# The last six gathers' rows copied one by one by the sync queue in a graph attention kernel

## The edit

The gathers of tiles 14 and 15 of the chunks 46 and 47, and of the last two tiles of chunk 48 (128 and 32 edges), are no longer issued. The kernel gets the source nodes in a second layout, `src_line`, of which the sync queue loads those of the six tiles into one partition of `normal`, which is free by then. In each step of the loop on the chip the sync queue loads sixteen of them into registers and copies sixteen table rows, each by a DMA of its own, to a table `late` in HBM. Ahead of its other work in the steps 45, 46 and 47 it loads two tiles of `late` into `rows` for the chunk after, and VectorE waits for them beside the gathers. The change is described as 544 rows; by the code it is five tiles of 128 and one of 32, 672 rows, in 42 steps.

```diff
@@ -48,9 +48,10 @@
 BUFS = 3
 QUAD = 4
 RAW = 24
-
-
-def gnn_program(nc, x, src_t, dst_t, dst_runs, half_marks, tile_marks, dst_line, edge, w_src, w_dst, w_edge,
+EACH = 16
+
+
+def gnn_program(nc, x, src_t, src_line, dst_t, dst_runs, half_marks, tile_marks, dst_line, edge, w_src, w_dst, w_edge,
                 a_src, a_dst, a_edge, out, nodes, edges):
     node_tiles = x.shape[0] // P
     groups = node_tiles // NGRP
@@ -67,6 +68,21 @@
     sums = nc.dram_tensor("sums", (wide, G * GC), F32, kind="Internal").ap()
     base = nc.dram_tensor("base", (wide, P), F32, kind="Internal").ap()
     peaks = nc.dram_tensor("peaks", (wide, G), F32, kind="Internal").ap()
+
+
+    last_tile = -(-edges // P) - (chunks - 1) * TILES - 1
+    late_tiles = {chunks - 3: range(TILES - 2, TILES), chunks - 2: range(TILES - 2, TILES),
+                  chunks - 1: range(last_tile - 1, last_tile + 1)}
+    late_from, late_to = BUFS, BUFS * ((chunks - 1) // BUFS - 1)
+    late_rows = late_from * EACH
+    late_home = {}
+    for late_c, some in late_tiles.items():
+        for t in some:
+            held = min(P, edges - (late_c * TILES + t) * P)
+            late_home[late_c, t] = (late_rows, held)
+            late_rows += held
+    assert late_rows <= late_to * EACH
+    late = nc.dram_tensor("late", (late_to * EACH, NROW), F32, kind="Internal").ap()
 
     ctx = ExitStack()
     with ctx:
@@ -194,6 +210,8 @@
         normed = hot[:, :, :, :].rearrange("p q t f -> p (q t f)")[:, 0:NGRP * G * DH].rearrange(
             "p (t g k) -> p t g k", t=NGRP, g=G)
 
+        late_ids = normal[:, :, :, :].rearrange("p b t f -> p (b t f)").bitcast(I32)[0:1, 0:late_to * EACH]
+
         end_buffer = xe[:, (chunks - 3) % BUFS, :, :]
         part_rows, part_own, part_other = (end_buffer[:, 4 * k:4 * k + 4, :] for k in range(3))
         part_divisors = below
@@ -260,6 +278,10 @@
         def gathers(c):
 
             return TILES if not (isinstance(c, int) and c == chunks - 1) else -(-edges // P) - (chunks - 1) * TILES
+
+        def own_gathers(c):
+
+            return late_tiles[c][0] if isinstance(c, int) and c in late_tiles else gathers(c)
 
         def real(c, some):
 
@@ -336,9 +358,14 @@
 
             return max(0, min(TILES, RAW - c * TILES)) if isinstance(c, int) else 0
 
+        def late_count(c):
+
+            return sum(len(some) for d, some in late_tiles.items() if d < c)
+
         def fetched(c, i, q):
 
-            return 16 * (TILES * i + gathers(c) - raw_tiles(q))
+            spared = sum(TILES - own_gathers(d) for d in late_tiles if d < c and d % BUFS == q) if isinstance(c, int) else 0
+            return 16 * (TILES * i - spared + own_gathers(c) - raw_tiles(q))
 
         block = ctx.enter_context(nc.Block())
 
@@ -422,6 +449,10 @@
             load_windows(1, 0, 1)
             load_windows(2, 0, 2)
             load_runs(2, 0, 2)
+            sp.wait_ge(S["n_turned"], len(quads_all))
+            for (c, t), (first, held) in late_home.items():
+                at = (c * TILES + t) * P
+                sp.dma_start(late_ids[0:1, first:first + held], src_line[0:1, at:at + held]).then_inc(S["late_ids_in"], 16)
             sp.dma_start(base_tiles[:, node_tiles, :], zeros[:, 0:P]).then_inc(S["base_out"], 16)
             sp.dma_start(out_tiles[:, node_tiles, :], zeros[:, 0:P]).then_inc(S["fill_out"], 16)
 
@@ -440,10 +471,30 @@
                     hold(S["windows_out"], u * 16)
                     sp.dma_start(out[bass.ds(first, P), :], result[:, s, :]).then_inc(S["windows_out"], 16)
 
+            def fetch_late(c):
+
+                _, from_rows = nc.values_load_multi_w_load_instructions(
+                    late_ids[0:1, bass.ds(c * EACH, EACH)], engines=[mybir.EngineType.SP], min_val=0, max_val=nodes - 1,
+                    skip_runtime_bounds_check_because="source nodes of the edges, as the gathers use them unchecked")
+                for k in range(EACH):
+                    sp.dma_start(late[bass.ds(c * EACH + k, 1), :], table[bass.ds(from_rows[k], 1), :]
+                                 ).then_inc(S["late_out"], 16)
+
+            def load_late(c):
+
+                sp.wait_ge(S["late_out"], 16 * EACH * (late_to - late_from))
+                sp.wait_ge(S["msg_ready"], 2 * (c - BUFS) + 2)
+                wait(sp, S["late_in"], 16 * late_count(c))
+                for t in late_tiles[c]:
+                    first, held = late_home[c, t]
+                    sp.dma_start(rows[0:held, c % BUFS, t, :], late[first:first + held, :]).then_inc(S["late_in"], 16)
+
             def step(c, i, q):
 
                 if isinstance(c, int) and c == 0:
                     return
+                if isinstance(c, int) and c + 1 in late_tiles:
+                    load_late(c + 1)
                 after = ahead(c, i, q, 2)
                 if after:
                     hold(S["z_ready"], c)
@@ -460,6 +511,7 @@
                         store_base(some)
                     return
                 if isinstance(c, int) and c == 2:
+                    sp.wait_ge(S["late_ids_in"], 16 * len(late_home))
                     sp.wait_ge(S["base_out"], 16 * (len(fills) + 1))
                     for n in range(3):
                         load_base(n, 0, n)
@@ -468,6 +520,8 @@
                     hold(S["result_ready"], c - 2)
                     load_base(c, i, q)
                 store_windows(c - 2)
+                if not isinstance(c, int):
+                    fetch_late(c)
 
             over(sp, chunks, BUFS, step)
             firsts = [sp.value_load(hm_i[0:1, 0, u:u + 1], min_val=0, max_val=nodes)
@@ -551,7 +605,7 @@
 
             def step(c, i, q):
                 g_.wait_ge(idx_in[q], 16 * (i + 1))
-                for t in range(raw_tiles(c), gathers(c)):
+                for t in range(raw_tiles(c), own_gathers(c)):
                     if t % HALF == 0:
                         wait(g_, S["msg_ready"], 2 * (c - BUFS) + t // HALF + 1)
                     if t % HALF == 0 or t == raw_tiles(c):
@@ -1164,6 +1218,8 @@
                     v.wait_ge(S["node_rows"], min(cells, node_tiles + (d + 1) * TILES))
                 if raw_tiles(d) < gathers(d):
                     v.wait_ge(gather_sem[q], fetched(d, i, q))
+                if isinstance(d, int) and d in late_tiles:
+                    v.wait_ge(S["late_in"], 16 * late_count(d + 1))
                 v.wait_ge(S["he_ready"], d * len(packs) + len(packs_of(d)))
                 link(v.tensor_reduce(edst_edge, he[:, q, :, ROW:HROW].rearrange("p t (a h) -> p t h a", a=PARTS),
                                      AX.X, ALU.add))
@@ -1397,7 +1453,8 @@
     starts = (np.arange(P) * (edges // P))[:, None]
     dst_line = here[np.maximum(starts - 1 + np.arange(edges // P + 1)[None, :], 0)]
     arrays = {
-        "x": x, "src_t": np.ascontiguousarray(src.reshape(-1, P).T), "dst_t": np.ascontiguousarray(here.reshape(-1, P).T),
+        "x": x, "src_t": np.ascontiguousarray(src.reshape(-1, P).T), "src_line": src[None, :],
+        "dst_t": np.ascontiguousarray(here.reshape(-1, P).T),
         "dst_runs": runs.reshape(chunks, P, 3 * P), "half_marks": np.ascontiguousarray(half_marks),
         "tile_marks": np.ascontiguousarray(tile_marks), "dst_line": dst_line, "edge": edge,
         "w_src": a["L0_gnn_W_src"], "w_dst": a["L0_gnn_W_dst"], "w_edge": a["L0_gnn_W_edge"],
```

More of the change, by code:

```diff
@@ L224, in gnn_program @@
             weights_ready rescale_ready diag_ready factors_ready wt_ready msg_ready
-            agg_done agg_out carried final_link half_result result_ready windows_out part_link part_ready quarter_ready
+            agg_done agg_out carried final_link half_result result_ready windows_out part_link part_ready late_ids_in late_out late_in quarter_ready
             any_fill any_in any_ids any_fetched any_turned any_z any_zt any_spread any_logits any_below any_exps
```

## The program it belongs to

```python
# 6,250 nodes, 100,000 edges sorted by dst, 128 features, 4 heads of 32, one layer
h = jnp.maximum(_layernorm(x, axis=-1), 0.0)
h_src = (X @ W_src.T).reshape(n, H, D)          # X is h
h_dst = (X @ W_dst.T).reshape(n, H, D)
e_src = jnp.einsum('nhd,hd->nh', h_src, attn_src)
e_dst = jnp.einsum('nhd,hd->nh', h_dst, attn_dst)
e = _leaky_relu(e_src[src] + e_dst[dst])
a = _edge_softmax(e, dst, n)                    # softmax over the edges of one dst
m = a[:, :, None] * h_src[src]
h_neigh = jax.ops.segment_sum(m, dst, num_segments=n)
h_edge = (X_edge @ W_edge.T).reshape(-1, H, D)
e_edge = jnp.einsum('ehd,hd->eh', h_edge, attn_edge)
e2 = _leaky_relu(e_edge + e_dst[dst])
a2 = _edge_softmax(e2, dst, n)
h_edge_agg = jax.ops.segment_sum(a2[:, :, None] * h_edge, dst, num_segments=n)
out = x + (h_dst + h_neigh + h_edge_agg).reshape(n, H * D)
```

## The kernel as it stood

| what | us |
|---|---|
| median of 3 runs (lowest, highest) | 1017.58 (1015.97, 1017.61) |
| the profiled execution, its own time | 1016.27 |
| its span | 1014.4 |
| TensorE matmuls busy | 894.2 (88%) |
| VectorE busy | 796.4 (79%) |
| GpSimd busy | 747.4 (74%) |
| ScalarE busy | 347.5 (34%) |
| the gathers of L560, 758 of them | 717.7 busy, 232.0 idle before them |

### Its profile

The page is one execution under the profiler, slowest core; times in us unless marked ns, Lnnn a source line. Parts: engine busy times, 40 slices in busy tenths (PEclk is TensorE's granted clock), DMA queues, the critical chain, the costliest instruction groups (busy, mean ns, idle before and its releaser), DMA issues.

```text
span 1014.4 us, 21888 instructions
## 1 busy us (share of the span) xinstructions
PE 894.2 (88%) x5608; PEld 748.5 (74%) x5608; DVE 796.4 (79%) x2177; ACT 347.5 (34%) x793; POOL 747.4 (74%) x797
## 2 busy tenths in 40 slices
PE   5889899999999988888998899889898988898897
PEld 4787777787877777766776777677677867776686
DVE  7787788888888777867787777777677867777886
ACT  6942233343323323322342333233322322332231
POOL 6777777777777777777777777777777777777770
PEclk9999999999999999999999999999989999999999
DMA  9769454454544444543454454345444544444430
GB/s 260 235 187 323 140 160 133 122 170 117 168 122 135 154 118 125 165 117 115 133 157 116 117 155 135 115 120 161 126 115 127 164 117 117 141 149 115 119 77 20
DMA packets 116188, 143.67 MB, mean 142 GB/s; under 512 B 39872, under 2 KB 97104, under 8 KB 109888
## 3 DMA queue, kind: packets, MB, share of 16 engines
q1 hardware_dynamic: 90704, 88.99, 27.6%
q0 software_dynamic: 25024, 54.35, 20.8%
q10 hardware_dynamic: 432, 0.00, 0.0%
HBM read 126.80 MB, written 16.46 MB: 141 GB/s over the span
## 4 chain that ended last, share of the span: by engine, by line
POOL 50%; issue 19%; PE 16%; DVE 9%; SPq 2%; DMA 1%; ACT 1%; POOLq 0%; DVEq 0%; ACTq 0%
POOL rows L560 48%; PE proj_ps L657 6%; PE agg_ps L708 6%; POOL rows L531 2%; PE turn_ps L645 1%; SPq L432 1%; SPq L431 1%; PE agg_ps L718 1%; DVE msg L1133 1%; DVE msg L1130 1%; DVE wt_ps L1214 1%; DVE run_max L1215 1%; PE agg_ps L628 1%; DVE wt_ps L1181 1%; DVE run_max L1182 1%
## 5 line engine op out<-in xcount | busy, mean ns | idle before, releaser
L560 POOL DMA_INDIRECT rows<-table,idx x758 | 717.7, 947 | 232.0 <-issue 229.8
L708 PE MATMUL agg_ps<-msg,hot_memory 128*128 128x264 f32 x1564 | 412.9, 404 | 0.6 <-DVE xn L1269 0.6
L708 PEld LDWEIGHTS agg_ps<-msg,hot_memory 128*128 128x128 f32 x1564 | 291.5, 199 | 43.7 <-DVE xn L1269 0.8
L657 PE MATMUL proj_ps<-w_edge_t,xe 128*128 128x132 f32 x1564 | 271.2, 310 | 0.2 <-ACT turned L853 0.2
L657 PEld LDWEIGHTS proj_ps<-w_edge_t,xe 128*128 128x128 f32 x1564 | 239.9, 191 | 12.8 <-ACT turned L853 0.5
L853 ACT ACTIVATE turned<-turn_ps 128x512 bf16<-128x512 f32 x196 | 116.7, 596 | 352.2 <-PE turn_ps L645 343.7
L865 ACT ACTIVATE he<-proj_ps 128x432 f32<-128x432 f32 (+1 forms) x293 | 138.6, 490 | 104.4 <-PE proj_ps L658 104.3
L658 PE MATMUL proj_ps<-window,turned 128*128 128x12 bf16 x782 | 133.7, 171 | 0.0
L645 PE MATMUL turn_ps<-ident,hot_memory 128*128 128x128 f32 x782 | 126.2, 285 | 0.0
L1041 DVE TENSOR_TENSOR hot_memory<-wt_ps,rel 128x1024 f32<-128x1024 f32 x98 | 118.9, 1215 | 0.1
L1133 DVE TENSOR_TENSOR msg<-he,wt_ps 128x1024 f32<-128x1024 f32 (+1 forms) x100 | 118.8, 1188 | 0.0
(11 more groups left out here) (137 smaller groups left out, 854.6 us busy)
## 6 DMA issues: line engine op xcount, KB each, us to landing
xe<-edge SPq DMA_DIRECT2D x49, 1024.0 KB
rows<-table,idx POOLq DMA_INDIRECT x758
runs<-dst_runs SPq DMA_DIRECT2D x49, 192.0 KB
base_rows<-base SPq DMA_DIRECT2D x98, 64.0 KB
out<-result SPq DMA_DIRECT2D x94, 64.0 KB
table<-hot_memory SPq DMA_DIRECT2D x12, 272.0 KB
base<-xn SPq DMA_DIRECT2D x3, 1024.0 KB, 10.6
out<-xn SPq DMA_DIRECT2D x3, 1024.0 KB
```

What stands on the lines that cost most here:

```text
L560: g_.indirect_dma_start(out=rows[0:held, q, t, :], out_offset=None, in_=table[:, :], in_offset=bass.IndirectOffsetOnAxis(ap=idx[0:held, id ...
L657: pe.matmul(proj_ps[n % 2][:, o:o + ROW], xe[:, q, t, :], w_edge_t[:, :], start=True, stop=True)
L708: pe.matmul(agg_ps[s][:, 0:G * GC], hot[:, q, t, :], msg[:, t, :, :].rearrange("p g k -> p (g k)"), start=(t == s * HALF), stop=False)
```

## A guess before measuring

Gathers on GpSimd bound the middle (19.97 us a chunk), VectorE and TensorE the end. With 0 to 0.3 us credited for removed gathers and copies just about filling the sync queue's step, it expected 1018 us, between 1014 and 1070.

## On the chip

Run time went up by 35.2%.

| | before | after |
|---|---|---|
| median of 4 runs, us | 1016.8 | 1374.39 (1373.54 to 1375.58) |
| ratio, 95% interval | | 1.3518 [1.3494, 1.3541] |
| span of the profiled execution, us | 1014.4 | 1372.8 |

The kernel is 357.6 us slower. Where the experiments are set against 1016.6 us, that is the median of thirteen runs of the kernel before.

The account below looks back on a forecast made before the run.

Parts of the forecast that it names:

- Its rival: Loop steps: at 0.7 us a row or more the sync queue needs over 21.5 us, about 1070 us; slower: 0.40.
- What bounds the kernel: Middle: gathers set the pace, 19.97 us a chunk; the sync queue is on no chain, some 10.5 us free.
- What six gathers are worth: After 931.77 us: six gathers removed, 7.5 us of GpSimd, 0 to 0.3 us credited, TensorE being as late.
- What one copy costs: Sync queue in the loop: 0.55 to 0.7 us a row with two changing addresses, 9 to 11 us a step.
- What the rest of the step costs: Sync queue's existing work: near 9.5 us of a 19.97 us step; 1 us added for the sixteen registers.
- The sum: Queue as bound: over 21.5 us a step, 42 steps at 1.5 us are 63 us, less some 10 us slack.
- Contention: Loop: if the copies fit, loads come some 10 us later, still in time, and the gathers' pace stays.

## Afterwards

### Why the prediction was wrong

**The main cause of the 357.6 us** is the time that the sync queue needs to work through its own instructions: with sixteen single-row copies a step it takes 28.3 us on average, where the gathers had set a pace of 19.97 us in the middle of the kernel. With the sixteen copies of a step made by one DMA, the same bytes moved and the six gathers still gone, the kernel took 1020.43 us, against 1374.39 us. That it is the number of instructions and not of DMA packets shows with sixteen copies of one piece each: the sync queue's transfers had 92,828 packets, as with the one DMA, and the kernel took 1327.13 us. With eight rows a step it took 1040.76 us, with twelve 1199.36 us, with sixteen 1374.39 us: little until the queue's free time is used up, and then about 1 us for each further copy. Its step took 20.3 us with eight copies and 24.2 us with twelve.

**The forecast** was 1018 us, between 1014 and 1070 us, with a queue that just fits in the step. Its rival, that the queue becomes the bound, was the right mechanism, named at about 1070 us and a chance of 0.40 for slower. It was sized far too small.

- *What bounds the kernel.* That in the kernel before the gathers set the pace and the sync queue has time to spare was right. The queue waited 433.3 us for VectorE's results before and 19.5 us after. That it would still just about fit in the step was wrong.
- *What six gathers are worth.* I credited 0 to 0.3 us of their 7.5 us, as TensorE is as late as they are in the last chunks. This held: with the gathers gone and the queue relieved, the last gather started 34.4 us ahead of the end and not 25.2 us, and the time was not lower than before (1020.43 against 1016.6 us). From the landing of the last gather ahead of the removed ones to the end it was 80.6 us, with the six gathers 80.1 us. The chain there goes through VectorE's scans and TensorE's sums, not through GpSimd. One reading was off without harm: VectorE waits for the last gathers ahead of the logits at 991.86 us, not ahead of the scan at 993.38 us, and what came last there was ScalarE's result (0.53 us of waiting).
- *What one copy costs: the step that failed.* I took 0.55 to 0.7 us from loads that follow each other in 0.54 us. Those have an issue of 0.33 to 0.36 us, and I assumed the same issue for the copy of a row and added only for the second address. The copy's issue took 0.68 us, and 0.97 us passed from one copy to the next. Over sixteen copies this is 15.5 us in place of 9 to 11 us. With a constant source address (the kernel took 1257.3 us, mostly for the address work and the load of registers that fell away), with one piece of 127 floats in place of eight of 17 (1327.13 us), or with the destination in SBUF (1316.71 us) the issue was still 0.67, 0.61 and 0.67 us. So the length doesn't come from any of the three alone, and the reason is still open.
- *What the rest of the step costs.* I put 9.5 us, and 1 us for the sixteen registers. It was 12.0 us in a step in the middle (725.15 to 752.62 us) and 12.9 us on average. The load of the sixteen registers was sized well, 1.09 us. The loads from the indices to the base rows lasted 6.9 us in that step, where they had lasted 6.2 us before. And a pause of 3.1 us each time the loop on the chip began anew, once in three steps, was in no term; before it was 0.8 us.
- *The sum.* For the case that the queue is the bound I had a step of 21.5 us, 42 of them at 1.5 us over the gathers' pace, less 10 us of slack. The step was 28.3 us: 4.4 us of the 6.8 us that were missing lie in the copies, 2.4 us in the rest. The 42 steps took 383.9 us more than before, 9.1 us each, and 25.2 us came back behind them.
- *Contention.* I expected the gathers to keep their pace, and they did where they had their indices: 0.94 us each and 0.30 us between, as before. They lost 365.3 us waiting for the indices that the sync queue loads behind its copies.

The Trainium skill, in DMA: Bandwidth & Descriptors, "Why a DMA increments its semaphore by 16 and not by 1", has the number of engines follow from the shape, and the issuing sequencer itself write what is missing to sixteen increments.

### What to carry to other kernels

A queue that is on no chain has a budget, the step's length less the time that its instructions take, and that time has to be added up from issues, address arithmetic, register loads and the waits between them, over a whole period and not between two picked instructions. A small copy is not cheaper to issue than a large load: here 544 bytes took 0.68 us and the load of a megabyte 0.34 us of the same queue. Before work is taken from the engine with the most of it, look whether the chain still goes through that engine where the work is taken away.

### What the runs showed of the hardware that was not expected

- A copy of one table row took the sync queue 0.68 us to issue, twice the 0.34 us of a load of 1 MB on the same queue. In seven bursts of the kernel after the first copy took 0.81 to 0.85 us. One DMA of sixteen rows from HBM to HBM took about the same, 0.62 us in the median of 42.
- With eight or more copies in each of the loop's three steps, the queue of instruction loads moved 82 or 83 packets (0.67 to 0.68 MB), with one DMA a step or none of them 16 packets (0.13 MB). The pause at the start of each pass of the loop was 3.1 us in the kernel after (710.22 to 713.36 us), 0.84 us with one DMA a step. That the longer loop body is loaded again at each pass fits both, but no run tests it by itself.

The kernel after, and the one with one DMA a step:

```profile
699.81 10.41 SPq L480 DMA_DIRECT2D late<-table  x11
713.36 0.36 SPq L381 DMA_DIRECT2D idx<-src_t  x1
...
q14 instruction: 83, 0.68, 0.1%
```

```profile
511.15 0.61 SPq L479 DMA_DIRECT2D late<-table  x1
512.60 0.36 SPq L381 DMA_DIRECT2D idx<-src_t  x1
...
q14 instruction: 16, 0.13, 0.0%
```

- The granted clock of TensorE was 0.80 between 723 and 1306 us after the change, 0.97 from 126.6 to 923 us before. TensorE had matmuls for 67% of the time there, before for 89%. The sums' matmuls took 425 ns in place of 404 ns. TensorE has 5% of the chain, and with one DMA a step both the time and the clock (0.97) were back. So the lower clock isn't what makes the kernel slow. That it comes from TensorE's idle time fits this, but no run tests it.
